# Key splitting and value preparation of the second attention moved ahead of it; batch 0 normalised alone

**Trace summary.** How to read it: one execution, slowest core, us unless ns; L and a number is a source line. 1 busy time by engine, 2 the same in 40 slices (tenths; PEclk the granted TensorE clock), 3 DMA queues, 4 the chain that set the end, 5 groups by cost and what they waited for, 6 DMA issues and landing times.

```text
span 487.5 us, 7113 instructions
## 1 busy us (share of the span) xinstructions
PE 410.5 (84%) x2604; PEld 311.8 (64%) x2604; DVE 336.1 (69%) x693; ACT 210.6 (43%) x357; POOL 156.9 (32%) x151
## 2 busy tenths in 40 slices
PE   4999766379999887999999989998989889937475
PEld 1556555255555455877999978887868767724454
DVE  1634878855888994347676677677683768695984
ACT  1443024136676655255666646655533323201111
POOL 1000110975765311133444545555530002015000
PEclk9999899557999998999999999999999999977579
DMA  8800020111222200112323523242100000000002
GB/s 252 275 0 3 0 87 1 43 45 45 53 82 67 68 1 1 43 46 65 108 87 93 201 65 85 69 122 74 32 5 1 0 2 0 0 1 0 0 20 68
DMA packets 16066, 26.93 MB, mean 55 GB/s; under 512 B 2400, under 2 KB 7072, under 8 KB 16032
## 3 DMA queue, kind: packets, MB, share of 16 engines
q1 hardware_dynamic: 16032, 26.48, 17.7%
HBM read 25.36 MB, written 1.05 MB: 54 GB/s over the span
## 4 chain that ended last, share of the span: by engine, by line
PE 46%; DVE 32%; issue 8%; ACT 7%; DMA 3%; POOL 2%; SPq 1%; DVEq 0%; ACTq 0%
PE banks L1055 6%; PE banks L1057 6%; PE banks L1056 6%; DVE arena_f L1298 5%; PE banks L447 3%; PE banks L1634 3%; PE banks L990 3%; PE banks L468 3%; DVE xn_all L202 2%; ACT arena_r L1245 2%; DVE xn_all L1043 2%; DVE arena_f L1804 2%; DVE arena_f L839 2%; DMA arena_r<-arena_r 2%; PE banks L949 2%
## 5 line engine op out<-in xcount | busy, mean ns | idle before, releaser
L1175 POOL TENSOR_TENSOR arena_r<-arena_f,arena_r 128x512 fp32r<-128x512 f32 x47 | 63.6, 1353 | 94.3 <-ACT arena_r L1193 94.2
L1301 DVE TENSOR_TENSOR arena_r<-arena_f,arena_r 128x512 fp32r<-128x512 f32 x44 | 46.5, 1056 | 33.5 <-ACT arena_r L1245 33.5
L1055 PE MATMUL banks<-xt_hi,arena_r 128*128 128x512 f32 x148 | 63.6, 429 | 5.5 <-DVE xt_lo L1614 2.1
L1055 PE MATMUL banks<-arena_r 128*128 128x256 f32 x200 | 57.4, 287 | 7.2 <-DVE arena_r L1301 5.8
L1057 PE MATMUL banks<-xt_hi,arena_r 128*128 128x512 f32 x148 | 59.0, 399 | 0.0
L1056 PE MATMUL banks<-xt_lo,arena_r 128*128 128x512 f32 x148 | 58.9, 398 | 0.0
L1057 PE MATMUL banks<-arena_r 128*128 128x256 f32 x200 | 56.5, 282 | 0.0
L1056 PE MATMUL banks<-arena_r 128*128 128x256 f32 x200 | 56.5, 282 | 0.0
L839 DVE TENSOR_REDUCE arena_f<-banks 128x4 f32<-128x1024 f32 x32 | 38.6, 1214 | 17.2 <-PE banks L949 17.0
L1298 DVE TENSOR_TENSOR arena_f<-arena_f 128x512 f32<-128x512 f32 x44 | 38.3, 870 | 16.7 <-ACT arena_f L1240 16.7
L1055 PEld LDWEIGHTS banks<-arena_r 128*128 128x128 f32 x200 | 38.0, 190 | 11.9 <-DVE arena_r L1301 8.8
(11 more groups left out here) (239 smaller groups left out, 823.9 us busy)
## 6 DMA issues: line engine op xcount, KB each, us to landing
arena_f<-in_l1f_w SPq DMA_DIRECT2D x47, 256.0 KB, 2.6
arena_f<-in_l1a_k SPq DMA_DIRECT2D x8, 512.0 KB, 3.6
arena_f<-in_l2f_w SPq DMA_DIRECT2D x6, 384.0 KB, 3.5
CT<-in_ctx_t SPq DMA_DIRECT2D x2, 512.0 KB, 5.6
X<-in_x SPq DMA_DIRECT2D x2, 512.0 KB, 7.6
CN<-in_ctx SPq DMA_DIRECT2D x1, 1024.0 KB, 10.9
out_x<-X SPq DMA_DIRECT2D x2, 512.0 KB, 4.0
arena_f<-in_l0a_w SPq DMA_DIRECT2D x1, 768.0 KB, 7.7
```

The lines of the kernel that those rows point to most:

```text
L1055: pe.matmul(out, ll, rh, start=start, stop=False, skip_group_check=True)
L1175: pool.tensor_tensor(self.w_lo[load % self.PARTS][:, :], self.w[load % self.WRING][:, :], f(self.w_hi[load % self.PARTS][:, :]), ALU.subtr ...
L1301: dve.tensor_tensor(self.quarter(self.h_lo, i), self.quarter(self.gated, i), f(self.quarter(self.h_hi, i)), ALU.subtract).then_inc(self.h_ ...
```

**Timings so far.**

| | us |
|---|---|
| median of 3 runs | 491.33 |
| lowest, highest | 489.35, 494.66 |
| profiled execution, its own time | 489.29 |
| span of its profile | 487.5 |

**Reference program.**

```python
# feature map of q, k: where(x > 0, x + 1, exp(x))
x = x + tanh(g_xattn[0]) * L0_xattn(layernorm(x), ctx, Wq, Wg, bg, Wkv, Wo)   # linear attention, 16 heads
x = x + tanh(g_ffn[0])   * L0_ffn(layernorm(x), ...)                          # adapters: 8 experts of rank 16, top 2
x = x + tanh(g_xattn[1]) * L1_xattn(layernorm(x), ctx, ctx, gamma)            # below
x = x + tanh(g_ffn[1])   * L1_ffn(...)                                        # then four more stages

def L1_xattn(q, k, v, gamma):            # 8 heads of 16 rows; keys and values are ctx itself
    qh, kh, vh = q.reshape(B, 8, 16, Lq), k.reshape(B, 8, 16, Lk), v.reshape(B, 8, 16, Lk)
    sm = softmax(einsum('bhdq,bhdl->bhql', qh, kh) / 4, axis=-1)
    return gamma * einsum('bhql,bhdl->bhdq', sm, vh).reshape(B, Dv, Lq)
```

**Change tried.** Four keys are loaded behind the first loads, into buffers (`k_raw`) that now lie past the first attention's arena; ScalarE's rounding and GpSimd's subtraction for batches 0 to 3 stand in the first attention's streams, as does ScalarE's copy of the selectors. GpSimd pads and copies the values of the first three batches once the first attention is done. The layer norm in front of the second attention has three pieces, batch 0, batches 1 to 3 and batches 4 to 7; the third is computed inside the attention, its moments behind batch 0's maxima and its scaling behind batch 1's.

```diff
@@ -113,6 +113,7 @@
 
 CONST_COLS = 2 * P + 20
 L1A_ARENA = 8000
+L0A_END = 16009
 HEAD_ONLY = 2984
 L2A_ARENA = 10664
 L2F_ARENA = 13224
@@ -139,7 +140,7 @@
 class Norm:
 
 
-    PIECES = {3: ((0, 1, 2, 3), (4, 5, 6), (7,))}
+    PIECES = {2: ((0,), (1, 2, 3), (4, 5, 6, 7)), 3: ((0, 1, 2, 3), (4, 5, 6), (7,))}
     PLAIN = ((0, 1, 2, 3), (4, 5, 6, 7))
 
     def __init__(self, m, stage):
@@ -317,6 +318,9 @@
         pool.wait_ge(m.const_in, 32)
         for g in range(NG):
             norm.gpsimd(pool, g)
+        pool.wait_ge(norm.rstd, norm.piece_at(NG - 1))
+        for b in range(G):
+            m.early["keys_low"](pool, b)
 
     def scalar(act):
         def keys(b):
@@ -353,6 +357,7 @@
         act.wait_ge(bg_ready, 1)
         gates(0, 0)
         gates(0, 1)
+        m.early["keys_high"](act, 0)
         for b in range(NB):
             if b == 0:
                 rows(1)
@@ -363,6 +368,9 @@
                 gates(1, b - 2)
             if b + AHEAD < NB:
                 keys(b + AHEAD)
+            if b + 1 < G:
+                m.early["keys_high"](act, b + 1)
+        m.early["selectors"](act)
 
     def vector(dve, next_moments, next_head):
         def key_features(b):
@@ -660,8 +668,8 @@
                 into = hidden[g][:, j, :].rearrange("p (e r) -> p e r", e=E)
                 dve.scalar_tensor_tensor(into, down, 0.0, spread, ALU.max, ALU.mult).then_inc(hidden_ready, 1)
 
-        def outputs(g):
-            for j in range(G):
+        def outputs(g, places=range(G)):
+            for j in places:
                 b = G * g + j
                 dve.wait_ge(out_ready, b + 1)
                 dve.scalar_tensor_tensor(m.X[:, b, :], out_bank(j), gate, m.X[:, b, :], ALU.mult, ALU.add).then_inc(m.x_done, 1)
@@ -673,9 +681,15 @@
         route(0)
         project(1)
         route(1)
-        outputs(0)
-        next_moments(dve, 0)
+        queries_norm = m.early["queries_norm"]
+        query_rows = lambda b: m.xn_all[:, b, :]
+        outputs(0, (0,))
+        queries_norm.piece_moments(dve, 0)
+        outputs(0, (1, 2, 3))
         next_head(dve)
+        queries_norm.piece_scale(dve, 0, query_rows)
+        queries_norm.piece_moments(dve, 1)
+        queries_norm.piece_scale(dve, 1, query_rows)
         outputs(1)
 
     def rows(pe, g):
@@ -737,7 +751,6 @@
     scale = m.work([P, 1])
     q_hi = m.xt_hi[:, :, :, :].rearrange("p c b n -> p (c b n)").rearrange("p (b d) -> p b d", b=NB)
     q_lo = m.xt_lo[:, :, :, :].rearrange("p c b n -> p (c b n)").rearrange("p (b d) -> p b d", b=NB)
-    k_raw = [m.work([P, QUADS, D]) for _ in range(2)]
     k_stack = [m.work([P, QUADS, D], F32R) for _ in range(KRING)]
     q_stack = [m.work([P, QUADS, D], F32R) for _ in range(RING)]
     lower = [m.work([H, D], F32R) for _ in range(2)]
@@ -747,6 +760,8 @@
     probs = m.work([P, PB, 2, KC, D])
     inv = m.work([P, D])
     ratio = m.work([P, D])
+    assert m.used["f"] >= L0A_END
+    k_raw = [m.work([P, QUADS, D]) for _ in range(2)]
     sel_in, sel_ready = s("sel_in"), s("sel")
     k_in = [s("k_in_even"), s("k_in_odd")]
     k_hi_ready, k_ready, pads, v_ready = s("k_hi"), s("k"), s("pads"), s("v")
@@ -771,11 +786,10 @@
             after(sp, k_ready, 2 * (b - 1))
             sp.dma_start(k_raw[b % 2][:, :, :], m.dram["l1a_k"][b, :, :].rearrange("p (q n) -> p q n", q=QUADS)).then_inc(k_in[b % 2], 16)
 
-        sp.wait_ge(m.x_done, m.x_at(0, NB))
-        keys(0)
-        keys(1)
+        for b in range(G):
+            keys(b)
         for b in range(NB):
-            if b + 2 < NB:
+            if G <= b + 2 < NB:
                 keys(b + 2)
             if b == NB - 2:
                 m.early["weights"](sp)
@@ -784,18 +798,23 @@
                 row = 64 * a + STACK
                 sp.dma_start(f(q_stack[b % RING][row:row + 1, :, :]), f(lower[b % 2][4 * a:4 * a + 4, :])).then_inc(row_in, 16)
 
+    def keys_low(pool, b):
+        pool.wait_ge(k_hi_ready, b + 1)
+        for a in range(2):
+            rows = slice(64 * a + 2 * HD, 64 * a + 3 * HD)
+            pool.tensor_tensor(k_stack[b % KRING][rows, :, :], k_raw[b % 2][rows, :, :], f(k_stack[b % KRING][rows, :, :]), ALU.subtract).then_inc(k_ready, 1)
+        pool.wait_ge(k_ready, 2 * b + 2)
+
+    def keys_high(act, b):
+        act.wait_ge(k_in[b % 2], 16 * (b // 2 + 1))
+        after(act, lowered, QUADS * (b - KRING + 1))
+        act.activation(k_stack[b % KRING][:, :, :], k_raw[b % 2][:, :, :], ACT.Copy).then_inc(k_hi_ready, 1)
+
+    def selectors(act):
+        act.wait_ge(sel_in, 32)
+        act.activation(sel[:, :, :, :], sel_raw[:, :, :, :], ACT.Copy).then_inc(sel_ready, 1)
+
     def gpsimd(pool):
-        norm.gpsimd(pool, 0)
-        norm.gpsimd(pool, 1)
-
-        def keys(b):
-            pool.wait_ge(k_hi_ready, b + 1)
-            pool.wait_ge(q_split, b + 1)
-            for a in range(2):
-                rows = slice(64 * a + 2 * HD, 64 * a + 3 * HD)
-                pool.tensor_tensor(k_stack[b % KRING][rows, :, :], k_raw[b % 2][rows, :, :], f(k_stack[b % KRING][rows, :, :]), ALU.subtract).then_inc(k_ready, 1)
-            pool.wait_ge(k_ready, 2 * b + 2)
-
         def queries(b):
             pool.wait_ge(q_hi_ready, b + 1)
             pool.tensor_tensor(q_lo[:, b, :], m.xn_all[:, b, :], f(q_hi[:, b, :]), ALU.subtract).then_inc(q_split, 1)
@@ -806,28 +825,33 @@
             for e in range(2):
                 pool.tensor_copy(v_pad[b % RING][:, :, :, 3 * HD * e:3 * HD * e + HD], src[:, :, :, e, :]).then_inc(v_ready, 1)
 
-        queries(0)
-        keys(0)
-        queries(1)
-        keys(1)
+        pool.wait_ge(m.x_done, m.x_at(0, NB))
         pool.memset(ones_pad[:, :, :], 0.0).then_inc(pads, 1)
         for n in range(RING):
             pool.memset(v_pad[n][:, :, :, :], 0.0).then_inc(pads, 1)
         pool.wait_ge(pads, 1 + RING)
         for e in range(2):
             pool.memset(ones_pad[:, e, HD * e:HD * e + HD], 1.0).then_inc(pads, 1)
-        for b in range(NB):
+        for b in range(RING):
             values(b)
+        norm.piece_gpsimd(pool, 0)
+        queries(0)
+        norm.piece_gpsimd(pool, 1)
+        for b in range(1, G):
+            queries(b)
+        norm.gpsimd(pool, 1)
+        for b in range(2, NB):
+            if b >= RING:
+                values(b)
             if b + 2 < NB:
                 queries(b + 2)
-                keys(b + 2)
+                pool.wait_ge(q_split, b + 3)
+                keys_low(pool, b + 2)
 
     def head(dve):
         dve.wait_ge(sel_ready, 1)
-        norm.scale(dve, 0, lambda j: m.xn_all[:, j, :])
 
     def vector(dve, next_moments, next_head):
-        norm.vector(dve, 1, lambda j: m.xn_all[:, G + j, :])
         dve.wait_ge(sel_in, 32)
         m.step(dve.tensor_tensor(scale[:, :], m.tg[:, 1:2], gamma[:, :], ALU.mult))
         m.wait_steps(dve)
@@ -872,6 +896,10 @@
                 m.early["norm"].piece_scale(dve, 0, lambda n: m.xn_all[:, n, :])
             if b < NB:
                 largest(b, 3)
+            if b == 0:
+                norm.moments(dve, 1)
+            elif b == 1:
+                norm.scale(dve, 1, lambda j: m.xn_all[:, G + j, :])
         following = m.early["norm"]
         row = lambda b: m.xn_all[:, b, :]
         following.piece_moments(dve, 1)
@@ -881,14 +909,6 @@
         add(NB - 1)
 
     def scalar(act):
-        act.wait_ge(sel_in, 32)
-        act.activation(sel[:, :, :, :], sel_raw[:, :, :, :], ACT.Copy).then_inc(sel_ready, 1)
-
-        def keys(b):
-            act.wait_ge(k_in[b % 2], 16 * (b // 2 + 1))
-            after(act, lowered, QUADS * (b - KRING + 1))
-            act.activation(k_stack[b % KRING][:, :, :], k_raw[b % 2][:, :, :], ACT.Copy).then_inc(k_hi_ready, 1)
-
         def queries(b):
             act.wait_ge(norm.xn, norm.xn_at(b + 1))
             act.activation(q_hi[:, b, :], m.xn_all[:, b, :], ACT.Copy).then_inc(q_hi_ready, 1)
@@ -916,8 +934,8 @@
                 queries(b + 2)
             if i == 2 and b + 1 < NB:
                 stack(b + 1)
-            if i == 3 and b + 2 < NB:
-                keys(b + 2)
+            if i == 3 and G <= b + 2 < NB:
+                keys_high(act, b + 2)
             if b == NB - 1 and i < 3:
                 m.early["high_part"](act, i)
 
@@ -1008,6 +1026,7 @@
             if 0 <= t - LAG - 2 < STEPS:
                 products(*divmod(t - LAG - 2, 2))
 
+    m.early.update(keys_low=keys_low, keys_high=keys_high, selectors=selectors, queries_norm=norm)
     return {"load": load, "moments": norm.moments, "head": head, "sync": sync, "gpsimd": gpsimd, "scalar": scalar, "vector": vector, "tensor": tensor}
 
 
```

**Predicted.** The prediction took a start-up, not an engine's throughput, to bound the kernel around the change. It summed 8.5 - 2 - 0.5 = 6 us, 6.5 with a chance of a better clock, to 484.8 us, between 480.5 and 489.

**Effect.** The edit hardly moved the run time (-0.45%).

| | before | after |
|---|---|---|
| median of 20 runs, us | 491.09 | 489.39 |
| lowest, highest | 489.35, 494.78 | 487.79, 491.77 |
| ratio to before, 95% interval | | 0.9955 (0.9936 to 0.9973) |
| profiled execution, its span | 489.29, 487.5 | 488.87, 487.1 |

The account below looks back on a forecast made before the run.

Parts of the forecast that it names:

- The step that failed: First attention: moved key work fits gaps of ScalarE and an idle GpSimd, TensorE setting the pace; no cost or up to 1 us.
- its strongest way to the other side: First attention: GpSimd's four key subtractions, 19 us, slow VectorE, or a late key load stalls ScalarE; ends at about 493 us.
- The saving at the start: Start of the second attention: without the key subtraction there, the first row maximum starts at about 85 us, 8.5 us earlier.
- The return for the moved normalisation: Second attention: moments of batches 4 to 7 stand between maxima of batches 0 and 1, costing about 2 us in all.
- their scaling, expected in idle time: Second attention: scaling of batches 4 to 7, a batch later than their moments, mostly falls into idle time.
- The value preparation in the adapters: Adapters: value padding beside their routing on VectorE may cost 0.5 us.

**Why the prediction was wrong.**

The forecast was 484.8 us, 6.5 less than before, from 8.5 us saved at the start of the second attention, 2 given back to a moved normalisation, 0.5 lost in the adapters, and none to 1 us in the first attention. Measured were 489.39 us against 491.09, ratio 0.9955 (0.9936 to 0.9973).

- **The main cause of the small gain: GpSimd's key subtractions, moved into the first attention, hold up VectorE there.** The step that failed is "In the first attention the moved work lies in gaps of ScalarE and on an idle GpSimd, with TensorE setting the pace, at no cost or up to 1 us". VectorE's operations with both inputs in SBUF (the memory of the kernel's buffers) took 5.41 us for two instead of 1.28, and 1.83 instead of 0.43; TensorE waited for them, and the last output of the first attention came at 65.09 instead of 61.90 us. With the subtraction cut to almost nothing, and all else of the move kept, it came at 60.99 and the kernel took 485.33 us (ratio to the kernel before 0.9858); with the same work divided into instructions a quarter as long it came at 62.28 and the kernel took 485.48 us (0.9871). So by the times some 4 of the 4.3 us that were missing (6.5 forecast, 2.2 by the ratio) hang on the length of these instructions. Added to the kernel before on spare memory, the subtractions put that output at 67.67 and the time at 494.75 us beside 491.8. The prediction named this as its strongest way to the other side, from the four scalings that took 6.52 us beside a subtraction instead of 1.38, yet gave it nothing in the sum: it looked at which engine was idle and not at which instructions would run beside the moved ones.
- **A second loss, not foreseen: the adapters ran partly at half clock.** TensorE's first groups there took 1.97 and 3.99 us instead of 1.10 and 2.12, the adapters 16.3 us instead of 14.3, and their first output, 3.2 us late by the first point, became 5.1 late (81.36 against 76.23). This loss does not need the first one: with the key split put back behind the adapters the first attention ended at 61.50 us, and the adapters still took 16.2. Nor does a delay bring it every time: in the kernel before with the subtractions added, they took their usual 14.3 us in spite of a larger delay. What decides when the clock falls was not settled.
- **The saving at the start was right.** From the adapters' first output to the first maximum it took 8.5 us instead of 17.4, 8.9 saved where 8.5 were forecast. With the key split put back there, it took 14.1 and the kernel 490.92 us (ratio 0.9993): without the key move nothing measurable is left of the gain.
- **The return for the moved normalisation was 2.5 us, with 2 forecast.** The first row maximum of the second attention is 3.8 us early, the last query stack's copy (ScalarE, 151.17 against 152.46 us) only 1.3: the moments of batches 4 to 7 took 1.9 of it (the copy for batch 2 is 1.9 early), and their scaling, expected in idle time, most of the rest (1.3 from batch 3 on). No run tried this part by itself.
- **The value preparation in the adapters was forecast at 0.5 us; its cost in the changed kernel stays open.** Moved behind the query splits there, it saved 0.6 us in the adapters by the traces, which show TensorE at half clock beside it; the median fell from 489.39 to 487.21 us, but the intervals of the ratios (0.9955 and 0.9918) overlap. Where the subtraction is divided, the move brought the adapters from 17.8 to 15.9 us in the traces and the kernel from 485.48 to 483.79 us, with overlapping intervals too.

The sum with the measured terms is 8.9 - 5.1 - 2.5 = 1.3 us, which is what the traces show at the end of the second attention (178.39 against 179.67 us); the medians differ by 1.7. The traces do not show all of the 4 us that dividing the subtraction brings between the medians: there the divided kernel is 2.0 us ahead of the changed one at the end of the second attention. Another 1.5 us is what the changed kernel's traced execution lost between 355 and 381 us at a lower clock, in a stage that neither edit touches, and whether its other executions lose it was not traced.

**What to carry to other kernels.**

Work moved onto an idle engine is not free if its instructions hold up those of another engine that the pace hangs on: look in the trace for a place where the two already run side by side (here the four scalings, 6.52 us instead of 1.38), and price the move by what the neighbour's instructions cost there. If GpSimd must run beside VectorE, give it short instructions, and put them beside VectorE operations that read PSUM, the memory of TensorE's results (0.41 us either way). An engine that is busy most of the time, as TensorE was in the first attention (38.4 us of the 42 from 20 to 62), can hide another that is only a little behind it.

**What the runs showed of the hardware.**

- GpSimd holds up VectorE by whole instructions, not by a share: meeting a subtraction of 16x1024 (2.4 us) cost up to some 2 us, and with 16x256 (24.18 / 32 = 0.76 us) two operations together lost 0.5 us (1.81 against 1.28). VectorE operations with two SBUF inputs were lengthened; L389, reading PSUM, took 0.41 us beside the subtraction as without it, and a RECIPROCAL with one SBUF input 0.25 us either way (33.20 us).
- GpSimd's clearing of memory, which reads nothing, and its copies lengthened VectorE's scalings from SBUF to SBUF too: four took 2.01 us beside two clearings of 128x512, 3.50 and 3.63 us beside five and the copies, and 1.38 alone.
- Dividing the subtraction cost GpSimd little: 24.18 us against 19.7 for the same elements.
- Where TensorE's half clock falls differs from kernel to kernel, and so does its price. Before, it lay in the tail of the first attention (four matmuls at 57.41 us took 2.07 us instead of 1.03), where it cost little: from the sixth to the last output it took 5.6 us, and 5.3 in the kernel with the subtraction nearly left out, whose matmuls kept their 1.13 us there. After, it lay mostly in the adapters' matmuls, where it was paid for. With the subtraction divided, and with the key split put back, it fell in both places.
